# Dummy matmuls at both ends of TensorE's program, and one split of a K group moved ahead of the next projection

## The chip, the cores and the metric

The kernel runs on all 8 cores of one Trainium2 chip, four cores to a die. The cores do not talk to each other: each computes its own 512 rows of the output. The time of a run is the time of its slowest core, in device microseconds (us).

## The reference, cut to what matters

One transformer block on x of shape (2, 2048, 128): a layer norm, then attention with 16 heads of width 8, and beside it a feed-forward part with 8 low-rank experts and top-2 gating.

```python
xn = _layernorm(x)
q = _split_heads(xn @ q_w.T + q_b, 16) / sqrt(8)     # 16 heads x 8
k = _split_heads(xn @ k_w.T + k_b, 16)
v = _split_heads(xn @ v_w.T + v_b, 16)
attn = softmax(einsum('bhqd,bhkd->bhqk', q, k))
attn_out = (attn @ v) @ out_w.T + out_b
logits = xn @ gate_w.T + gate_b                       # 8 experts, top 2
ffn_out = sum over e of gate_e * (relu(xn @ wi.T + bi + (xn @ A_e.T) @ B_e.T) @ wo.T + bo)
out = x + attn_out + ffn_out
```

## The kernel before, in words

A core owns 512 queries and reads all 2048 tokens of its batch, its own 512 first. The tokens come in four groups of 512 (`x0` to `x3`). The order on every engine is written out by hand; each engine runs its own list, and semaphores tie the lists together.

**The front.** SyncE (SP) loads x0, the Q and K weights, x1, and the rest. VectorE (DVE) takes the statistics of group 0, then of group 1, and only then writes the normalised tokens of group 0 (`normalise(0)`). So the arrival of x1 decides when TensorE (PE) can start on x0. Until then PE runs `WARM` dummy matmuls of the identity with itself into `psO`, a bank that real work overwrites later. PE then transposes a group into a bank of `psE` (`fill("x0")`), ScalarE (ACT) copies it to `xnT`, and PE projects it to K (`project(g, wk)`) or, for the core's own group, to Q (`project(NG, wqs)`).

**The split in three.** Scores are bf16 products of float32 values, so K and Q are cut in three bf16 parts, high, middle and low. ACT writes the high part, PE subtracts it in the bank (`take_part(g, n, 0)`), ACT writes the middle part, PE subtracts it (`take_part(g, n, 1)`), DVE writes the low part (`low_part(g, n)`). The groups go in the order 0, Q, 1, 2, 3 (n = 0 to 4); "the second K group" is group 1, "the third" group 2.

**The round trip.** For each finished group SP issues three stores of its parts to scratch in memory (`k_slots`, `q_slots`, L289) and then loads them in another layout into `kM` and `qM` (L302, L298). SP does it in this order: stores of group 0, of Q, of group 1, then the loads of the three, then groups 2 and 3. The first scores of the main loop (`max_scores(0)`, L829) wait for the loads of Q, group 0 and group 1.

**Gating.** DVE computes the expert choice in small steps (L531 to L549). The exponential of it is ACT's (L662), which waits for `lg` (L533), and the high parts of groups 2 and 3 stand behind it in ACT's list.

**The main loop** computes, head by head, row maxima (PE L829, DVE L558), scores (PE L885), exponentials (ACT L714) and the products with V (PE L906).

**The tail.** The last products go into `psO`, ACT copies it in two halves (L722), and eight small matmuls (L945, L948) project the last pair of heads. Between the last products stand the last projections of the earlier heads (`project_pairs`, L915).

Of the kernel before, what the change touches and what calls it, by code (L numbers as in the profile page):

```python
# [28 lines left out]
P = 128  # L29
# [8 lines left out]
NG = S // G  # L38
# [30 lines left out]
VISIT = 3  # L69
FIRST_VISIT, ROWS_BEHIND = 10, 4  # L70
NEB = 3
WARM = 14
Y_STEP = 1
TAIL = NSTEP - STEPS - LEAD + 2
A_AT = {NSTEP - 3: (0, 1), NSTEP - 2: (1, 2)}
# [49 lines left out]
def program(nc, io):  # L125
    with ExitStack() as ctx:
# [4 lines left out]

        ident, ident_bf, minus_bf = sb("ident", [P, P]), sb("ident_bf", [P, P], BF16), sb("minus_bf", [P, P], BF16)
        pack = {name: sb(name, [P, sum(n for _, n in parts_of)]) for name, parts_of in PACKS.items()}

        def weight(name):
# [49 lines left out]
        psM, psE, psO = ps("psM", [P, 2, 2, G]), ps("psE", [P, NEB, G]), ps("psO", [P, TQ])  # L185


        psKQ = [psM[:, g // 2, g % 2, :] for g in range(NG)] + [psO[:]]
# [279 lines left out]
        def _(dve):  # L468
# [28 lines left out]
            def low_part(g, n):  # L497

                if n == 0:
                    dve.wait_ge(loaded["w_qk"], 16)  # L500
                    dve.wait_ge(scaled, 2)
                dve.wait_ge(mid_taken, n + 1)
                dve.tensor_scalar(parts[:, g, 2, :], psKQ[g], qbs[:, 0:1] if g == NG else kb, None, ALU.add).then_inc(lo_ready, 1)  # L503
# [22 lines left out]
            low_part(0, 0)  # L526
            normalise(3)
            low_part(NG, 1)
            dve.wait_ge(bank_read, visit_no["ga1"] + 1)
            dve.wait_ge(loaded["w_rows"], 16)  # L530
            then(dve.tensor_tensor(gate[:], ga[:, :, 0:E], gate_row.unsqueeze(1).broadcast_to([P, GT, E]), ALU.add))  # L531
            then(dve.tensor_reduce(mx[:], gate[:], AX.X, ALU.max))
            dve.tensor_tensor(lg[:], gate[:], bc(mx[:]), ALU.subtract).then_inc(lg_ready, 1)  # L533
            low_part(1, 2)
            dve.wait_ge(ex_ready, 1)
            dve.wait_ge(consts, NCONST)
            then(dve.tensor_reduce(sm[:], ex[:], AX.X, ALU.add))
# [193 lines left out]
        def _(pe):  # L731
            def fill(name):

                i = visit_no[name]
                n = int(name[-1])
                if i >= NEB:
                    pe.wait_ge(bank_read, i - NEB + 1)
                if name[0] == "x":
                    for j in range(GT):
                        pe.wait_ge(xn_ready, n * GT + j + 1)  # L740
                        mm = pe.transpose(bank(i)[:, j * P:(j + 1) * P], xn[:, n * GT + j, :], ident[:])  # L741
                elif name[0] == "g":
                    for j in range(2):
                        t = 2 * n + j
                        mm = pe.matmul(bank(i)[:, j * GA:(j + 1) * GA], xnT[:, t * P:(t + 1) * P], w_ga, start=True, stop=True)
                elif name[0] == "a":

                    pe.wait_ge(am_ready, n + 1)
                    for j in range(GT):
                        mm = pe.transpose(bank(i)[:, j * P:(j + 1) * P], am[n][:, j, :], ident[:])  # L750
                else:
                    for j in range(GT):
                        t = n * GT + j
                        mm = pe.matmul(bank(i)[:, j * D:(j + 1) * D], xnT[:, t * P:(t + 1) * P], wv, start=True, stop=True)
                mm.then_inc(bank_filled, 1)

            def project(g, w):
                pe.wait_ge(bank_read, visit_no[f"x{g % NG}"] + 1)
                pe.matmul(psKQ[g], w, xnT[:, g % NG * G:(g % NG + 1) * G], start=True, stop=False,  # L759
                          skip_group_check=True).then_inc(kq_ready, 1)  # L760
# [9 lines left out]

            pe.wait_ge(consts, 4)

            for _ in range(WARM):
                pe.matmul(psO[:, 0:P], ident[:], ident[:], start=True, stop=True)
            def take_part(g, n, part):

                if part == 0:
                    pe.wait_ge(hi_ready, n + 1)
                    pe.wait_ge(minus_ready, 1)
                else:  # L780
                    pe.wait_ge(mid_ready, n + 1)
                pe.matmul(psKQ[g], minus_bf[:], parts[:, g, part, :], start=False, stop=True,  # L782
                          skip_group_check=True).then_inc(hi_taken if part == 0 else mid_taken, 1)

            fill("x0")
            pe.wait_ge(loaded["w_qk"], 16)
            project(0, wk)
            pe.wait_ge(scaled, 2)
# [10 lines left out]
            fill("x2")  # L799
            take_part(1, 2, 0)  # L800
            fill("x3")
            project(2, wk)
            take_part(1, 2, 1)
            project(3, wk)
            take_part(2, 3, 0)
            fill("v0")
# [104 lines left out]
            def project_pairs(a, b):  # L911

                for j in range(a, b):
                    pe.wait_ge(ctxA_ready, 2 * j // GT + 1)
                    pe.matmul(out_bank[j // (GT - 1)][:, j, :], ctxA[:, j * P:(j + 1) * P], out_w, start=True, stop=True).then_inc(projected, 1)  # L915
# [17 lines left out]
                    project_pairs(*A_AT[t])  # L933
            products(NSTEP // 2 - 2, queries[1])
            project_pairs(2, 3)
            products(NSTEP // 2 - 1, slice(0, TQ))
            project_pairs(3, GT)
            pe.wait_ge(loaded["w_end"], 16)
            for j in range(GT):
                if j % 2 == 0:  # L940
# [55 lines left out]
```

## Time and profile before

| | before |
|---|---|
| median of 3 runs (lowest, highest) | 210.82 us (208.93, 210.91) |
| the profiled execution's own time | 210.29 us |
| its span on the slowest core (core 1) | 208.4 us |
| spans of the 8 cores | 204.1 to 208.4 us |
| PE busy | 191.6 us (92%), 1737 instructions |
| DVE busy | 177.0 us (85%) |
| ACT busy | 165.4 us (79%) |
| POOL busy | 85.2 us (41%) |

The span is the time from the first to the last instruction of a core. The profiled execution took 1.89 us more than its longest span. Start times of rows are counted from the start of the span of the core that the row is from.

A float32 matmul stands in the trace as two MATMUL passes with a weight load (PEld) each, so `x28` on the dummy line are 14 matmuls.

### The profile page before, as it was taken

To read this page: it belongs to the slowest core of one execution; us is meant where nothing else is said; L and a number is where in the kernel's file an instruction comes from. 1 tells how busy PE (TensorE), PEld (TensorE's weight loads), DVE (VectorE), ACT (ScalarE), POOL (GpSimd) and SP (SyncE) were. 2 spreads that over 40 slices of the span, in tenths; PEclk is the share of its full clock that TensorE was granted. 3 is DMA by queue.
4 is the path that set the end of the run, shared out by engine and by line. 5 is a ranking of instruction groups with operands and counts; after the bars stand their busy time and mean duration, and the time that the engine had idled before them with its cause. 6 is when DMAs were issued, how large, how long until landed. Compare 5 with 4: busy or idle time off the path is not lost.

```text
span 208.4 us, 4796 instructions; the slowest of 8 cores (204.1 to 208.4 us)
## 1 busy us (share of the span) xinstructions
PE 191.6 (92%) x1737; PEld 73.8 (35%) x1737; DVE 177.0 (85%) x239; ACT 165.4 (79%) x328; POOL 85.2 (41%) x172
## 2 busy tenths in 40 slices
PE   6589979999899989989998999899899989989992
PEld 6445643245333323323332232233233323322341
DVE  4574769988799999999999999999999999935822
ACT  3038734215899999999999999999999999999962
POOL 1460267345523248217622931572196139212003
PEclk9859999999999999999999999999999999999998
DMA  5841328982032304141330000000000000000001
GB/s 108 199 158 32 88 75 259 286 227 61 5 58 62 92 23 111 39 100 44 86 99 16 4 14 6 1 6 11 0 4 15 4 1 3 15 0 15 4 3 50
DMA packets 12780, 12.43 MB, mean 60 GB/s; under 512 B 2484, under 2 KB 11796, under 8 KB 12756
## 3 DMA queue, kind: packets, MB, share of 16 engines
q1 hardware_dynamic: 11588, 11.88, 21.1%
q8 instruction: 14, 0.23, 0.4%
q0 software_dynamic: 1024, 0.11, 0.4%
q10 hardware_dynamic: 144, 0.13, 0.2%
q14 instruction: 10, 0.08, 0.2%
HBM read 7.16 MB, written 4.19 MB: 54 GB/s over the span
## 4 chain that ended last, share of the span: by engine, by line
PE 73%; DMA 9%; ACT 6%; issue 5%; DVE 3%; POOL 2%; SPq 1%; POOLq 0%; ACTq 0%
PE psO L906 29%; PE psM L829 17%; PE psE L885 12%; DMA qM<-m_rows 3%; DMA x<-in_x 3%; PE psE L854 3%; ACT x L703 2%; PE psM L759 2%; ACT probs L714 2%; DVE pmax L558 2%; DMA k_slots<-parts 2%; PE psE L741 2%; PE psO L861 2%; PE psE L769 2%; POOL qM L437 1%
## 5 line engine op out<-in xcount | busy, mean ns | idle before, releaser
L558 DVE TENSOR_REDUCE pmax<-psM 128x1 f32<-128x1024 f32 x128 | 148.3, 1219 | 5.7 <-PE psM L829 4.7
L714 ACT ACTIVATE probs<-psE 128x512 f32<-128x512 f32 x244 | 130.8, 599 | 4.5 <-PE psE L885 1.7
L906 PE MATMUL psO<-probs,v_aug 128*30 128x256 f32 (+1 forms) x1016 | 81.2, 392 | 4.8 <-ACT x L703 4.6
L885 PE MATMUL psE<-qM,kM 51*128 51x512 bf16 x244 | 50.7, 379 | 1.2 <-ACT probs L714 1.1
L829 PE MATMUL psM<-kM,qM 48*128 48x512 bf16 x256 | 49.9, 386 | 1.4 <-DMA kM<-k_slots 1.3
L437 POOL DMA_DIRECT2D qM<-m_rows x32 | 18.0, 565 | 44.1 <-ACT m_rows L679 43.9
L906 PEld LDWEIGHTS psO<-probs,v_aug 128*30 128x30 f32 x1016 | 19.9, 106 | 39.7 <-issue 26.6
L829 PEld LDWEIGHTS psM<-kM,qM 48*128 48x128 bf16 x256 | 12.3, 92 | 53.1 <-issue 29.3
L885 PEld LDWEIGHTS psE<-qM,kM 51*128 51x128 bf16 x244 | 21.3, 94 | 15.1 <-ACT probs L714 8.3
L403 POOL CAST m_parts<-rowmax 128x4 bf16<-128x4 f32 x16 | 2.9, 182 | 29.1 <-DVE rowmax L564 26.2
L686 ACT ACTIVATE hs<-psE,w_ffn 128x512 f32<-128x512 f32 x6 | 4.0, 686 | 7.7 <-PE psE L854 4.7
L430 POOL TENSOR_TENSOR sums<-x 30x512 f32<-30x512 f32 x6 | 7.8, 1297 | 0.5
L424 POOL TENSOR_TENSOR x<-x 30x512 f32<-30x512 f32 x6 | 7.6, 1259 | 0.5
L425 POOL TENSOR_TENSOR x<-x 30x512 f32<-30x512 f32 x6 | 7.6, 1260 | 0.5
L618 ACT COPY xnT<-psE 128x512 f32<-128x512 f32 x4 | 2.3, 586 | 6.7 <-PE psE L741 6.7
L465 POOL TENSOR_TENSOR xn<-xn 128x128 f32<-128x128 f32 x4 | 1.8, 452 | 14.2 <-ACT xn L726 14.1
L503 DVE TENSOR_SCALAR parts<-psM,w_qk 128x512 bf16<-128x512 f32 x4 | 3.0, 751 | 5.3 <-PE psM L782 5.3
L413 POOL TENSOR_TENSOR hT<-hs 128x512 f32<-128x512 f32 x4 | 5.1, 1268 | 5.8 <-ACT hs L686 5.8
L485 DVE BATCH_NORM_STATS2 stats<-x 128x6 f32<-128x128 f32 x16 | 3.5, 284 | 4.3 <-DMA x<-in_x 4.3
L382 POOL TENSOR_TENSOR am<-ga,mask 128x512 f32<-128x512 f32 x2 | 2.1, 1056 | 11.9 <-DVE mask L541 9.3
L714 ACT ACTIVATE probs<-psM 128x512 f32<-128x512 f32 x12 | 6.8, 636 | 0.0
L854 PE MATMUL psE<-amT,w_ffn 128*128 128x512 f32 x12 | 6.8, 644 | 0.0
(122 smaller groups left out, 165.5 us busy)
## 6 DMA issues: line engine op xcount, KB each, us to landing
kM<-k_slots SPq DMA_DIRECT2D x32, 96.0 KB, 2.7
qM<-q_slots SPq DMA_DIRECT2D x16, 96.0 KB, 2.8
k_slots<-parts SPq DMA_DIRECT2D x4, 336.0 KB, 3.5
x<-in_x SPq DMA_DIRECT2D x4, 256.0 KB, 5.9
k_slots<-parts SPq DMA_DIRECT2D x4, 224.0 KB, 3.5
w_ffn<-in_w_ffn SPq DMA_DIRECT2D x1, 834.0 KB, 9.6
qM<-m_rows POOLq DMA_DIRECT2D x32, 3.0 KB, 1.7
k_slots<-parts SPq DMA_DIRECT2D x4, 112.0 KB, 3.9
```

Source lines behind the costliest of these rows:

```text
L413: pool.tensor_tensor(hT[:, f, :], hs[f % 2][0][:], hs[f % 2][1][:], ALU.add).then_inc(h_ready, 1)
L424: pool.tensor_tensor(group(moved[0], 0), group(src, 0), group(moved[0], 0), ALU.add).then_inc(sums_step, 1)
L425: pool.tensor_tensor(group(moved[1], 0), group(src, 2), group(moved[1], 2), ALU.add).then_inc(sums_step, 1)
L430: pool.tensor_tensor(out[:], group(moved[0], 0), group(moved[1], 0), ALU.add).then_inc(sums_ready, 1)
L437: pool.dma_start(qM[r:r + NPART, h, :].rearrange("n (t q) -> n t q", q=P), m_rows[h % 2][:]).then_inc(rows_loaded[h % 2], 16)
L558: dve.tensor_reduce(pmax[:, h % 2, qt, c:c + 1], psM[:, m % 2, :, :], AX.XY, ALU.max).then_inc(m_done, 1)
L703: act.copy(acc[p % 2], psO[:]).then_inc(acc_saved, 1)
L714: act.activation(probs[:, n % NPB, :], ring(n), ACT.Exp).then_inc(exp_done, 1)
L829: mm = pe.matmul(psM[:, m % 2, half, :], qM[rows, h, qt * P:(qt + 1) * P], kM[rows, h, c * G:(c + 1) * G], start=True, stop=True)
L854: pe.matmul(z_bank(f), lora_b[:, f * P:(f + 1) * P], amT[s][:], start=False, stop=(s == 1), skip_group_check=True).then_inc(z_ready, 1)
L885: pe.matmul(ring(n), kM[rows, h, s * P:(s + 1) * P], qM[rows, h, :], start=True, stop=True).then_inc(scores_ready, 1)
L906: mm = pe.matmul(psO[32 * g:32 * g + VROWS, qs], v_aug[:, key_tile(s, n % 2), h // 2, w0:w0 + VROWS], probs[:, n % NPB, qs], start=first a ...
```

## The change

It has three parts.

1. `WARM` goes from 14 to 18 dummy matmuls ahead of the first transposes, and three more dummies stand between `fill("x0")` and the first projection. They write into the bank that group 3 is projected to later.
2. `take_part(1, 2, 1)`, the second subtraction of group 1, moves ahead of `project(2, wk)` on PE, and `low_part(1, 2)` moves ahead of the three gating steps L531 to L533 on DVE.
3. One dummy each behind the last two `project_pairs`, in the tail.

```diff
-WARM = 14
+WARM, WARM_AGAIN = 18, 3
...
             normalise(3)
             low_part(NG, 1)
+            low_part(1, 2)
             dve.wait_ge(bank_read, visit_no["ga1"] + 1)
             dve.wait_ge(loaded["w_rows"], 16)
             then(dve.tensor_tensor(gate[:], ga[:, :, 0:E], gate_row.unsqueeze(1).broadcast_to([P, GT, E]), ALU.add))
             then(dve.tensor_reduce(mx[:], gate[:], AX.X, ALU.max))
             dve.tensor_tensor(lg[:], gate[:], bc(mx[:]), ALU.subtract).then_inc(lg_ready, 1)
-            low_part(1, 2)
...
-            for _ in range(WARM):
-                pe.matmul(psO[:, 0:P], ident[:], ident[:], start=True, stop=True)
+            def warm(dst, n):
+
+                for _ in range(n):
+                    pe.matmul(dst[:, 0:P], ident[:], ident[:], start=True, stop=True)
+
+            warm(psO, WARM)
+
...
             fill("x0")
+            warm(psKQ[NG - 1], WARM_AGAIN)
             pe.wait_ge(loaded["w_qk"], 16)
             project(0, wk)
...
             fill("x3")
+            take_part(1, 2, 1)
             project(2, wk)
-            take_part(1, 2, 1)
             project(3, wk)
...
             project_pairs(2, 3)
+            warm(psM[:, 0, 1, :], 1)
             products(NSTEP // 2 - 1, slice(0, TQ))
             project_pairs(3, GT)
+            warm(psM[:, 1, 1, :], 1)
             pe.wait_ge(loaded["w_end"], 16)
```

On PE, around the transposes of x3 (L741), before and then with the change. L782 (L787 with the change) is a subtraction, L759 a projection.

```order
L782 MATMUL psM<-parts,minus_bf 128x512 [waits minus_ready,hi_ready]
L741 MATMUL psE<-ident,xn 128x128 [waits xn_ready,bank_read]
L741 MATMUL psE<-ident,xn 128x128 [waits xn_ready] x3
L759 MATMUL psM<-xnT,w_qk 128x512 [waits bank_read]
L782 MATMUL psM<-parts,minus_bf 128x512 [waits mid_ready]
L759 MATMUL psM<-xnT,w_qk 128x512 [waits bank_read]
L782 MATMUL psM<-parts,minus_bf 128x512 [waits minus_ready,hi_ready]
```

```order
L787 MATMUL psM<-parts,minus_bf 128x512 [waits minus_ready,hi_ready]
L741 MATMUL psE<-ident,xn 128x128 [waits xn_ready,bank_read]
L741 MATMUL psE<-ident,xn 128x128 [waits xn_ready] x3
L787 MATMUL psM<-parts,minus_bf 128x512 [waits mid_ready]
L759 MATMUL psM<-xnT,w_qk 128x512 [waits bank_read] x2
L787 MATMUL psM<-parts,minus_bf 128x512 [waits minus_ready,hi_ready]
```

The subtraction that waits for `mid_ready` now stands ahead of both projections.

On DVE, the same place, as one piece of the difference: L503 writes a low part.

```order
 L494 TENSOR_SCALAR xn<-x,mv,rstd 128x128 x3
 L503 TENSOR_SCALAR parts<-psO,qbs 128x512 [waits mid_taken]
-L531 TENSOR_TENSOR gate<-ga,w_rows 128x32 [waits w_rows_loaded,bank_read]
-L532 TENSOR_REDUCE mx<-gate 128x4 [waits link_dve]
-L533 TENSOR_TENSOR lg<-gate,mx 128x32 [waits link_dve]
 L503 TENSOR_SCALAR parts<-psM,w_qk 128x512 [waits mid_taken]
+L532 TENSOR_TENSOR gate<-ga,w_rows 128x32 [waits w_rows_loaded,bank_read]
+L533 TENSOR_REDUCE mx<-gate 128x4 [waits link_dve]
+L534 TENSOR_TENSOR lg<-gate,mx 128x32 [waits link_dve]
 L537 TENSOR_REDUCE sm<-ex 128x4 [waits consts,ex_ready]
```

Group 1's low part now comes ahead of the gating steps and no longer behind them.

On PE, the tail with the change. L776 is the dummy, L912 (L906 before) the products, L921 (L915 before) a projection, L953 (L945 before) the first of the eight last matmuls.

```order
L912 MATMUL psO<-probs,v_aug 30x256 x3
L921 MATMUL psM<-w_ffn,rest 128x128 [waits ctxA_ready]
L776 MATMUL psM<-ident 128x128
L912 MATMUL psO<-probs,v_aug 30x512 [waits exp_done]
L912 MATMUL psO<-probs,v_aug 30x512 x3
L921 MATMUL psM<-w_ffn,rest 128x128 [waits ctxA_ready]
L776 MATMUL psM<-ident 128x128
L953 MATMUL psE<-w_end,x 128x130 [waits last_saved,w_end_loaded]
```

Nothing else changes place; the two L776 rows are new, and the dummies wait for nothing.

## Rows read from the trace of the kernel before

**Rows 1.** Spans and mean granted TensorE clock, cores 0 to 2
```profile
core 0: 207.5 us, clock 0.987
core 1: 208.4 us, clock 0.980
core 2: 205.4 us, clock 1.000
```

**Rows 2.** Chain of waits, core 1, front: start us, us, what
```profile
1.65 5.87 DMA x<-in_x
...
21.65 0.76 DVE parts L503
```

**Rows 3.** Timeline, PE, core 1, front: start us, us, what, [idle before]
```profile
1.59 5.24 PE L774 MATMUL psO<-ident 128*128 128x128 f32 x28 [1.59 <-POOL ident L359]
9.12 1.24 PE L741 MATMUL psE<-ident,xn 128*128 128x128 f32 x4 [2.30 <-DVE xn L494]
11.13 2.05 PE L759 MATMUL psM<-xnT,w_qk 128*128 128x512 f32 x2 [0.77 <-ACT xnT L618]
...
20.37 1.02 PE L759 MATMUL psM<-xnT,w_qk 128*128 128x512 f32 x2
21.23 0.38 PE L782 MATMUL psM<-parts,minus_bf 128*128 128x512 bf16 x1
...
24.92 2.84 PE L754 MATMUL psE<-w_ga_v,xnT 128*128 128x128 f32 x24
...
29.07 0.39 PE L829 MATMUL psM<-kM,qM 48*128 48x512 bf16 x2 [1.31 <-DMA kM<-k_slots]
```

**Rows 4.** Stretches, core 1: us, busy (x) by engine, granted clock, DMA
```profile
6.83:9.12 2.29, 0.00 (x0) 0.00 (x0) 1.54 (x10) 0.00 (x0) 0.20 (x1) 0.95 0.77 155
9.12:11.13 2.01, 1.24 (x4) 0.75 (x5) 1.98 (x12) 0.59 (x1) 1.85 (x13) 0.50 0.90 221
...
15.74:17.00 1.26, 1.26 (x12) 1.19 (x11) 0.00 (x0) 1.22 (x3) 0.00 (x0) 1.00 0.20 37
```

**Rows 5.** Stretch between the dummies and the transposes, core 2
```profile
6.41:8.38 1.97, 0.00 (x1) 0.00 (x1) 1.54 (x10) 0.00 (x0) 0.21 (x1) 1.00 1.08 354
```

**Rows 6.** Timeline, PE, core 2, front
```profile
10.25 1.10 PE L759 MATMUL psM<-xnT,w_qk 128*128 128x512 f32 x2 [0.77 <-ACT xnT L618]
...
18.07 0.38 PE L782 MATMUL psM<-parts,minus_bf 128*128 128x512 bf16 x1
...
26.21 0.39 PE L829 MATMUL psM<-kM,qM 48*128 48x512 bf16 x2 [1.61 <-DMA kM<-k_slots]
```

**Rows 7.** Timeline, PE, core 0, the dummies
```profile
1.59 6.13 PE L774 MATMUL psO<-ident 128*128 128x128 f32 x28 [1.59 <-POOL ident L359]
```

**Rows 8.** Timeline, the DMA queue of SP, core 1
```profile
20.84 1.25 SPq L289 DMA_DIRECT2D q_slots<-parts  x3
...
22.43 1.24 SPq L289 DMA_DIRECT2D k_slots<-parts  x3
```

**Rows 9.** Timeline, DVE, core 1
```profile
20.72 0.19 DVE L531 TENSOR_TENSOR gate<-ga,w_rows 128x32 f32<-128x32 f32 x1
```

**Rows 10.** Timeline, PE and ACT, core 1, tail
```profile
199.58 0.65 ACT L714 ACTIVATE probs<-psE 128x512 f32<-128x512 f32 x1
199.98 0.49 PE L915 MATMUL psM<-w_ffn,rest 128*128 128x128 f32 x2
200.40 1.06 PE L906 MATMUL psO<-probs,v_aug 128*30 128x512 f32 x8
...
201.39 0.49 PE L915 MATMUL psM<-w_ffn,rest 128*128 128x128 f32 x2
...
202.05 0.46 PE L945 MATMUL psE<-w_end,x 128*128 128x130 f32 x2 [0.17 <-ACT x L722]
```

**Rows 11.** Chain of waits, core 1, tail
```profile
202.51 0.22 PE psE L948 x2
```

**Rows 12.** The page's granted clock in 40 slices, core 1
```profile
PEclk9859999999999999999999999999999999999998
```

## The prediction

> **What bounds the kernel now.** The time is that of the slowest core, so the first view is the list of cores: core 1 ends it at 208.4 us with the lowest mean clock, 0.980, while core 2 needs 205.4 us and never leaves full clock [rows 1]. The second is the timeline of TensorE (PE) on both. From the first scores (L829) to the end core 1 takes 208.4 - 29.07 = 179.33 us and core 2 takes 205.4 - 26.21 = 179.19 us [rows 1, 3, 6]. So the main loop costs every core the same, and what a core gains ahead of L829 comes out at its end almost whole. The question is what sets the start of L829.
>
> The chain of waits answers it. The arrival of x1 (issued at 1.65, 5.87 long) [rows 2] lets VectorE (DVE) finish the statistics and write the first normalised tile, which releases PE's transposes. PE had finished its dummies at 1.59 + 5.24 = 6.83 and sat idle 2.30 us until 9.12; then came transposes, 0.77 us of waiting for the copy, and the first projection at 11.13 [rows 3].
>
> The stretches show what that idleness cost. PE ran nothing from 6.83 to 9.12 and the granted clock there was 0.95, so it fell just before the end; from 9.12 to 11.13 it was 0.50, the 1.2 GHz level; from 15.74 on it was 1.00, 2.4 GHz [rows 4]. The same projection takes 2.05 us on core 1 and 1.10 us on core 2 [rows 3, 6]. Core 2's idle stretch was 1.97 us and its clock stayed at 1.00 [rows 5]. From the start of that projection to the second subtraction of group 1, core 1 needs 21.23 - 11.13 = 10.10 us and core 2 needs 18.07 - 10.25 = 7.82 us [rows 3, 6]. **The fall costs core 1 2.28 us.**
>
> **Part 1, the dummies ahead of x0.** Four more matmuls are 8 more passes. A pass at the low level is 6.13/28 = 0.219 us by core 0, whose dummies took longest and so ran low nearly throughout [rows 7]; at the high level it is 2.84/24 = 0.118 us by the float32 passes of the same width at L754 [rows 3]. Core 1 mixed both (5.24 us), so by the end it was at the high level, and 8 passes add 0.94 us (1.75 if low). Its dummies then end at 7.8, and the idle stretch shrinks from 2.30 to 1.35 us, well under the 1.97 us that core 2 came through. They end before 9.12, so the transposes are not delayed there. On a core whose x1 comes early they are, by up to 0.94 us, but such a core is not the slowest: core 2 has 3.0 us in hand.
>
> **The three dummies behind the transposes.** Six passes at the high level are 0.71 us, in the 0.77 us in which PE waits for ACT's copy [rows 3]; and PE is done with its last transpose a little before the copy starts. Cost 0. If the clock is low they are 1.31 us and the projection starts 0.54 us late. The low bound is 0, the high one 0.54; I take 0, since the clock should be up.
>
> So the clock should stay up through the projections: **-2.28 us on core 1**. Bounds: 0 if it falls all the same, -2.28 if it does not.
>
> A rule of the Trainium skill speaks against a gain of this size: "TensorE: Matmul & The Clock Gate", Part 1, tells modellers that the ramp penalty is below 1% of a typical kernel's span. By that rule at most 2.08 us of 208.4 could be won here; the sum would be 0.2 us higher. The trace's own 2.28 us are 1.09% of the span and go by a little beyond it.
>
> **Part 2, the subtraction and the low part.** In the old order the subtraction starts at 21.23, behind a projection that starts at 20.37 [rows 3]. Moved ahead, it starts at 20.37, and the low part, at 21.65 now [rows 2], could start at 21.65 - 0.86 = 20.79. DVE is free at 20.72, where the gating steps now start [rows 9], so with these moved behind it nothing holds it. But the low part only releases three stores, and SyncE's queue is still issuing Q's three until 20.84 + 1.25 = 22.09; group 1's go at 22.43 [rows 8]. So SP is late next, and of the 0.86 us only 22.43 - 22.12 = **0.31 us** remain (0.03 us between two issues). Bounds: 0, if the landing of the stores is set by something else than their issue, and 0.86, if the queue were free; the queue's row decides.
>
> What moves back: project(2) starts one subtraction later (0.38 us by its row at most [rows 3]), and the gating steps start 0.07 + 0.76 = 0.83 us later at most (the 0.07 from 20.72 to 20.79 and the low part's own time [rows 2]). ACT's exponential waits for them, and the high parts of groups 2 and 3, PE's subtractions and the V projections follow it. The V projections end at 24.92 + 2.84 = 27.76 and PE then idles 1.31 us before L829 [rows 3]; pushed by 0.83 they end at 28.59, and L829, 0.31 earlier, is at 28.76. This cover holds by 0.17 us. If it were gone, part 2 would give nothing, no more.
>
> **Part 3, the tail.** The first dummy stands between L915 and the last products. L915 starts at 199.98 and L906 at 200.40; the last exponential was done at 199.58 + 0.65 = 200.23 [rows 10], so PE itself, not the exponential, sets 200.40 and the dummy lies on the path. Its cost is unknown from both sides: 0.22 us, the pace of a two-pass matmul in a series (L948) [rows 11], or 0.42 us, the pace of L915 among products [rows 10]. The second stands behind the last L915 (201.39 + 0.42 = 201.81) and ahead of L945 at 202.05 [rows 10]: a hole of 0.24 us, which takes 0.22 for nothing or 0.42 for 0.18. I take 0.22 for the first, a plain two-pass matmul like L948, and 0.08 for the second: **+0.30 us**, bounds 0 and 0.60 (0 if the passes overlap with the weight loads of the products). There is nothing to be won there: from the fourth slice on all show 9 tenths of clock but the last, which lies behind the last matmul [rows 12].
>
> **Sum for core 1:** -2.28 - 0.31 + 0.30 = -2.29, span 206.1. Core 2 ends at 205.4 - 0.31 + 0.30 = 205.4 or, with the dummies in its way, less than 0.94 above; so core 1, whose x1 is latest, stays the slowest. With the 1.89 us around the span this gives **208.0 us** against 210.29 of the profiled execution, which itself is 0.53 below the median of the runs. The forecast names 208.0 also for the median: with the falls gone the spread that they caused goes too. How late x1 lands on the slowest core is chance: 9.12 against 8.38 and less on others, 0.7 us either way.
>
> **The rivals.**
>
> *One core falls after all (0.16).* The metric takes the worst of eight. If core 1 is mended but one like core 0 keeps its fall, that one sets the end: 207.5 + 1.89 = 209.4 us. For it: cores fell in different places with different idle stretches, so the mending needs all eight. Against: the change lessens idleness in both stretches on each of them.
>
> *The clock falls on the slowest core as before (0.08).* For it speaks that the transposes come at DVE's pace (four in 1.24 us with the clock already low, rows 4), so the filled stretch is still thin. The time would be 210.29 - 0.31 + 0.30 + up to 0.54 = 210.3 to 210.8 us, no change. The Trainium skill has a rule that would bring it about, in "TensorE: Matmul & The Clock Gate", Part 4: the full clock is not engaged by transposes, as they don't count as busy in the same way. By that rule only the dummies hold the clock up; core 2, at 1.000 through its transposes [rows 1], does not decide it.
>
> *Slower: dummies at the low level (0.06).* If the clock is still low when the 36 passes run, they take 36 x 0.219 = 7.88 us and end at 9.47, 0.35 us past 9.12; the three behind cost 0.54; the tail 0.30 to 0.60; the projections run low as before. Even with part 2's 0.31 that is 210.29 + 0.88 to 1.18 = 211.2 to 211.5 us. It decides where the low level lasts beyond about 8.5 us on the core with the latest x1. Core 0 shows that it can last past 7.7 [rows 7]; core 1 itself was up earlier. If a longer low stretch through the projections came on top, as much as another 2 us, the run would be slower by over 1%.
>
> *The change does less than it says (0.04):* the landing of the stores swallows the 0.31 and the tail costs 0.60, which gives 208.6 us with the clock mended.
>
> **From cases to numbers.** My forecast has 0.66. Its own range is 207.0 to 208.9 (0.7 either way for x1, 0.3 for the tail). For 8 in 10 the range also takes in the case of one fallen core at 209.4: 206.9 to 209.6; the two cases at 210.3 and above, 0.14, and the outer edges stay out. One per cent, 2.1 us, is about what a measurement of this kernel tells from no change; 208.0 is 1.1% below 210.29 and 1.3% below the median, so it lies close to that line. Of the forecast's 0.66 I count 0.53 as faster by over 1% and 0.13 within; of the fallen core's 0.16, 0.02 and 0.14; the next rival 0.08 within; the slower one 0.03 within and 0.03 beyond; the last 0.02 faster and 0.02 within. That makes 0.57, 0.40 and 0.03.
>
> **What would show it.** Part 1: a granted clock of 1.00 on all cores from the dummies on, the first projection 1.10 us long with the idle time before it still 0.77 or less, and about 7.8 us from there to the start of the second projection of the old order. Part 2: the stores of group 1 following Q's without a gap, and L829 still ended by the load of kM. Part 3: L912 0.6 us or so behind the projection ahead of it, in place of 0.42. The forecast is wrong if any core shows 0.50 in a slice of the front, if L829 is no longer released by a load, or if the span behind L829 leaves 179.2 to 179.3 us by more than the tail's 0.3.

## The result and the profile after

The changed kernel takes 207.78 us (median of 4 runs, 207.65 to 208.12) against 210.87 us (median of 4, 208.93 to 211.07) for the kernel before: a ratio of 0.990, with a 95% interval of 0.986 to 0.994. The forecast was 208.0 us. A second comparison in the last series gave 0.9905 (0.987 to 0.994). Both intervals leave out 1: it is faster, by about 1%. Ratios and intervals here and below leave out the slow runs (one die over 1% longer than the other at a lower clock, or over 1.5% above the fastest run of the same kernel), while medians and ranges take in all runs, so the two can differ.

The profiled execution took 207.84 us; its slowest core is core 2. The list of cores, which answers to [rows 1]:

```profile
core 0: 205.4 us, clock 0.995
core 1: 205.0 us, clock 0.998
core 2: 205.9 us, clock 0.997
core 3: 205.1 us, clock 0.995
core 4: 204.9 us, clock 0.998
core 5: 204.9 us, clock 1.000
core 6: 205.8 us, clock 0.995
core 7: 204.6 us, clock 0.999
```

The eight cores now take 204.6 to 205.9 us; core 2 of before, which had not fallen, took 205.4. No core is better than the best of before (204.1 us). The change made no core quick; it took away the fallen ones, those that had lost time at the low clock. On the page of core 2 the row of granted clock, against [rows 12]:

```profile
PEclk9999999999999999999999999999999999999998
```

The front of core 2 on PE, which answers to [rows 3] and [rows 6] (L776 are the dummies, L787 the subtractions, L835 the first scores):

```profile
1.59 6.71 PE L776 MATMUL psO<-ident 128*128 128x128 f32 x36 [1.59 <-POOL ident L359]
8.14 0.98 PE L741 MATMUL psE<-ident,xn 128*128 128x128 f32 x4
8.96 0.83 PE L776 MATMUL psM<-ident 128*128 128x128 f32 x6
9.89 1.10 PE L759 MATMUL psM<-xnT,w_qk 128*128 128x512 f32 x2
...
16.01 1.01 PE L741 MATMUL psE<-ident,xn 128*128 128x128 f32 x4 [0.20 <-ACT xnT L618]
16.85 0.38 PE L787 MATMUL psM<-parts,minus_bf 128*128 128x512 bf16 x1
...
19.46 0.39 PE L787 MATMUL psM<-parts,minus_bf 128*128 128x512 bf16 x1 [0.51 <-ACT parts L636]
...
26.21 0.39 PE L835 MATMUL psM<-kM,qM 48*128 48x512 bf16 x2 [1.28 <-DMA kM<-k_slots]
...
27.59 0.39 PE L835 MATMUL psM<-kM,qM 48*128 48x512 bf16 x2
```

The timeline lists no idle time of PE from 1.59 to the first projection, which takes 1.10 us and not 2.05. But the first scores start at 26.21, exactly where core 2 of before had them [rows 6], although its first projection started 0.36 us earlier (9.89 against 10.25). Something behind the projections took that back.

How late DVE writes the first normalised tokens, on core 1 before and on core 2 after:

```profile
8.75 1.09 DVE L494 TENSOR_SCALAR xn<-x,mv,rstd 128x128 f32<-128x128 f32 x4
```

```profile
7.66 1.08 DVE L494 TENSOR_SCALAR xn<-x,mv,rstd 128x128 f32<-128x128 f32 x4
```

**Where the time came from.** To compare cores whose x1 lands at different times I cut the span in four, each piece read off the PE timeline: up to the first projection; from there to the last transpose of x3; from there to the second pair of first scores (where all waits of the front are behind PE); and the rest.

| | core 1 before | core 2 after | difference |
|---|---|---|---|
| to the first projection | 11.13 | 9.89 | -1.24 |
| to x3's last transpose | 9.08 | 6.80 | -2.28 |
| to the second pair of first scores | 10.25 | 10.90 | +0.65 |
| to the end | 177.93 | 178.35 | +0.42 |
| sum | 208.4 | 205.9 | -2.45 |

The second line is the clock's gain, to the hundredth what was forecast. Of the first, 1.09 us is that DVE writes its first tokens at 7.66 and not at 8.75, because x1 landed earlier. That landing differs from core to core in both kernels and the change does not touch it, so this is chance. From there to the projection it is 2.23 us and not 2.38, and the 0.15 is the clock's; core 2 of before, which had not fallen, took 2.24. The third line should have been -0.31 and is a loss. Part of that loss is the choice of cores: core 2 itself took 10.54 us there before. As a mean over the eight cores it was 10.22 us before and 10.20 after: part 2 gained nothing there. The last line's mean went from 177.96 to 178.21, the tail's dummies; what is more on these two cores is spread between cores.

The dummies now stand on the path. The chain of waits of core 2 leads through them (1.59 to 8.30) into the transposes, which start 0.48 us behind DVE's first write where the cores that have to wait for it need 0.37. On core 5, where that write came at 6.57, the dummies last until 8.75 and the transposes start at 8.58, some 1.6 us late. It is not the slowest core (204.9 us), so this cost nothing here.

**The third line, reason one: the gating chain.** On core 1 the first scores are no longer released by any load:

```profile
19.41 0.39 PE L787 MATMUL psM<-parts,minus_bf 128*128 128x512 bf16 x1 [0.51 <-ACT parts L636]
...
24.80 0.39 PE L835 MATMUL psM<-kM,qM 48*128 48x512 bf16 x2
25.63 1.13 PE L769 MATMUL psE<-xnT,w_ffn 128*128 128x512 f32 x2 [0.43 <-ACT v_aug L628]
26.68 0.39 PE L835 MATMUL psM<-kM,qM 48*128 48x512 bf16 x2
```

PE stands 0.51 us for the high part of group 2, on all eight cores; before it stood for it on none. DVE and ACT of core 1 say why:

```profile
17.21 0.75 DVE L503 TENSOR_SCALAR parts<-psM,w_qk 128x512 bf16<-128x512 f32 x1
...
18.32 0.19 DVE L534 TENSOR_TENSOR lg<-gate,mx 128x32 f32<-128x32 f32 x1
```

```profile
18.54 0.23 ACT L662 ACTIVATE ex<-lg 128x32 f32<-128x32 f32 x1 [0.96 <-DVE lg L534]
18.68 1.25 ACT L636 ACTIVATE parts<-psM,w_qk 128x512 bf16<-128x512 f32 x2
```

The gating steps stand behind the low part that was moved ahead of them (17.21 + 0.75), ACT idles 0.96 us for `lg`, and the high part stands behind the exponential. Everything of PE behind it, the V projections too, comes that much later, and the second pair cannot start earlier than 10.05 us behind x3's last transpose. Six of the eight cores show exactly 10.05.

**Reason two: the queue that was to be quick is held.** The queue of SP on core 2, which answers to [rows 8] (start, us of the three issues together), and below it its piece of the chain of waits:

```profile
17.32 1.26 SPq L289 DMA_DIRECT2D q_slots<-parts  x3
18.63 3.10 SPq L289 DMA_DIRECT2D k_slots<-parts  x3
21.77 0.42 SPq L302 DMA_DIRECT2D kM<-k_slots  x1
```

```profile
18.63 0.64 SPq L289
...
19.30 1.96 SPq L289
...
23.18 2.89 DMA kM<-k_slots
```

Group 1's stores do follow Q's without a gap, as forecast (17.32 + 1.26 to 18.63). But the three take 3.10 us and not 1.24: one of them alone took 1.96. On the eight cores the three take 1.95 to 3.10 us, 2.44 in the mean, against 1.25 before, and the longest issue of a core 0.75 to 1.96 where one takes some 0.42. In the list of DMA packets one packet of 16 KiB on a queue of instruction code (q8 in the page's third section) is under way each time, on core 2 from 19.15, for 1.75 us. The kernel before has the same packet later, on core 2 at 21.15, beside a load: the two issues of `qM` (L298) there took 2.35 us, here 0.90.

A second, smaller packet of code also moved there. It has 8 KiB and its own queue (q14 in the same section), and on core 2 it starts at 18.71. In the four kernels without part 2 (before, part 1 alone, part 1 with the wait filled, and the filling alone) it starts 0.65 to 0.99 us behind the first store of group 0. In all those with part 2 it starts 2.8 to 3.3 us behind that store, which on most cores is where group 1's stores stand. Part 2 alone, with the 16 KiB packet out of the way, already has the three issues at 1.61 us in the mean in place of 1.25. That is more than the 0.31 us that part 2 was to bring.

**The tail.** PE on core 2, against [rows 10]:

```profile
197.32 0.49 PE L921 MATMUL psM<-w_ffn,rest 128*128 128x128 f32 x2
197.65 0.39 PE L776 MATMUL psM<-ident 128*128 128x128 f32 x2
197.96 1.06 PE L912 MATMUL psO<-probs,v_aug 128*30 128x512 f32 x8
198.96 0.49 PE L921 MATMUL psM<-w_ffn,rest 128*128 128x128 f32 x2
199.28 0.39 PE L776 MATMUL psM<-ident 128*128 128x128 f32 x2
199.61 0.46 PE L953 MATMUL psE<-w_end,x 128*128 128x130 f32 x2
```

From the projection to the products it is now 0.64 us, before 0.42: the first dummy costs 0.22. From the last projection to L953 it is 0.65, before 0.66: the second costs nothing.

### The profile page after: what moved, and what is told of

Same layout as the page of the kernel before. It is cut to its first block, busy times and chain, and to the rows that moved or that the text cites. A ratio compares the mean times of both kernels' runs of the same rounds, so it can differ in the third digit from the quotient of the medians.

```text
span 205.9 us, 4831 instructions; the slowest of 8 cores (204.6 to 205.9 us)
## 1 busy us (share of the span) xinstructions
PE 191.7 (93%) x1754; PEld 75.1 (36%) x1755; DVE 177.2 (86%) x239; ACT 165.1 (80%) x328; POOL 85.3 (41%) x172
## 4 chain that ended last, share of the span: by engine, by line
PE 67%; DVE 9%; ACT 8%; issue 7%; DMA 3%; SPq 3%; POOL 2%; POOLq 0%; ACTq 0%; DVEq 0%
PE psO L912 25%; PE psM L835 15%; PE psE L891 11%; DVE pmax L558 7%; ACT probs L714 5%; PE psO L776 3%; PE psE L860 3%; ACT x L703 2%; SPq L289 2%; DMA qM<-m_rows 2%; PE psO L867 2%; PE psE L769 2%; DMA kM<-k_slots 1%; PE psO L860 1%; PE psM L759 1%
## 5 line engine op out<-in xcount | busy, mean ns | idle before, releaser
L912 PE MATMUL psO<-probs,v_aug 128*30 128x256 f32 (+1 forms) x1016 | 81.2, 392 | 4.8 <-ACT x L703 4.6
L835 PE MATMUL psM<-kM,qM 48*128 48x512 bf16 x256 | 49.9, 386 | 1.5 <-DMA kM<-k_slots 1.3
L912 PEld LDWEIGHTS psO<-probs,v_aug 128*30 128x30 f32 x1016 | 19.9, 106 | 39.8 <-issue 26.1
L835 PEld LDWEIGHTS psM<-kM,qM 48*128 48x128 bf16 x256 | 12.3, 92 | 53.2 <-issue 29.3
L776 PE MATMUL psO<-ident 128*128 128x128 f32 x36 | 6.7, 373 | 1.6 <-POOL ident L359 1.6
L776 PEld LDWEIGHTS psO<-ident 128*128 128x128 f32 x36 | 6.5, 285 | 1.6 <-POOL ident L359 1.6
L679 ACT CAST m_rows<-psO 12x128 bf16<-12x128 f32 x15 | 3.8, 256 | 3.0 <-PE psO L851 2.9
```

Source lines behind the costliest of these rows:

```text
L776: pe.matmul(dst[:, 0:P], ident[:], ident[:], start=True, stop=True)
L835: mm = pe.matmul(psM[:, m % 2, half, :], qM[rows, h, qt * P:(qt + 1) * P], kM[rows, h, c * G:(c + 1) * G], start=True, stop=True)
L912: mm = pe.matmul(psO[32 * g:32 * g + VROWS, qs], v_aug[:, key_tile(s, n % 2), h // 2, w0:w0 + VROWS], probs[:, n % NPB, qs], start=first a ...
```

## The experiments

Every kernel is compared with the kernel before on the same chip; those of one series share its runs (medians 210.34, 210.64 and 209.79 us in the three series). In the profiles every core with a mean clock of 0.992 or less had a stretch at the 0.50 level in its first 40 us, and no core from 0.994 up had one. "Fallen" is therefore a core at 0.992 or less: 108 of 232 cores of the kernel before in the first series, at least one in each of its 29 runs. "Far fallen" is one below 0.985, 39 of these 232. The expectations name the theories by letters. A: a load of PE's instruction code holds the queue, so that part 2 gives nothing. B: the prediction's. C: the wait ahead of the first scores is a second place where the clock falls. D: the gating steps set the 10.05 us.

**Part 1 alone.** Against the kernel before:

```diff
-WARM = 14
+WARM, WARM_AGAIN = 18, 3
             fill("x0")
+            warm(psKQ[NG - 1], WARM_AGAIN)
```

> Only part 1 of the change: 18 dummy matmuls and three more, all else as before. Theory A (code load): the 28 more TensorE instructions of the seven dummies bring a 16 KiB code load forward by about 2 us, and SyncE's issue of group 1's stores is held while it runs, with part 2 or without it; the moved subtraction and low part then give nothing, and this kernel takes 207.5 us (the changed kernel's 207.78 less 0.22 for the tail), with an issue of over 1 us among the stores of group 1 or the first loads on most cores. Theory B (the prediction's): part 2 is worth 0.31 us and the tail dummies 0.22 to 0.30, so that without both the time is 207.8 to 207.9 us. In both the clock stays at 1.00 on all cores in the front.

Measured: 208.19 us (10 runs), ratio 0.9947 (0.9897 to 0.9996). Both expectations missed it: six runs took 207.18 to 208.29 and four 210.0 to 211.78, and these four each had a far fallen core. Two of the six (208.08 and 208.29) had one at 0.992. Only the run of 211.78 us was profiled, so where the clock fell in the other five is not shown. Its core 0 (the three others of its die took 204.5 to 205.1 us), PE, and then its stretches (us, busy and count for PE, PEld, DVE, ACT, POOL, granted clock, DMA):

```profile
26.12 0.61 PE L835 MATMUL psM<-kM,qM 48*128 48x512 bf16 x2 [2.82 <-DMA kM<-k_slots]
```

```profile
22.95:26.12 3.17, 0.35 (x5) 0.18 (x4) 0.38 (x4) 0.82 (x3) 2.75 (x4) 0.98 0.59 155
26.12:29.20 3.08, 3.08 (x6) 0.70 (x6) 1.23 (x1) 0.00 (x0) 3.08 (x2) 0.50 0.36 97
29.20:36.20 7.00, 7.00 (x20) 2.75 (x18) 4.84 (x4) 1.86 (x3) 1.32 (x2) 0.50 0.98 296
```

The front was saved and the clock fell in the next hole, the wait ahead of the first scores: PE idle for 2.82 us, then 10 us at the low level. From the second pair to the end this core needs 181.29 us, the others 177.8 to 178.3. The hole is that long because the issues of group 0 and of Q were both held:

```profile
14.69 3.02 SPq L289 DMA_DIRECT2D k_slots<-parts  x3
17.76 2.77 SPq L289 DMA_DIRECT2D q_slots<-parts  x3
```

The two took 1.28 and 1.25 us on core 0 of before. Only the second stands beside the 16 KiB packet (17.98, for 1.26 us); beside the first is the 8 KiB one (15.37, for 0.55 us).

**Parts 1 and 2, without the tail.** Against the changed kernel:

```diff
-            warm(psM[:, 0, 1, :], 1)
-            warm(psM[:, 1, 1, :], 1)
```

> The changed kernel without its two tail dummies. The first one lies on the path: from the start of the second to last L915-type projection to the last products it should be 0.42 us again and not 0.64, and the time 0.22 us less than the changed kernel, 207.5 to 207.6 us. Rival: the dummies hold something up in the tail, and without them it stays at 207.8.

Measured: 207.52 us (8 runs, 207.0 to 207.88), ratio 0.9913 (0.9876 to 0.9949); no core of 64 fallen. On core 0 it is 0.42 us again from the projection to the last products, and from the second pair to the end it is 177.92 us in the mean, 0.29 less than with the tail's dummies. As expected. Part 2, which shortens nothing in the mean, thus goes with a clock that does not fall a second time: 6 of 10 runs had a fallen core with part 1 alone, none of these 8 and none of the 11 of the changed kernel. PE's idle time ahead of the first scores is 0.63 to 2.82 us, mean 1.36, with part 1 alone, and 0.30 in the mean here.

**Wide dummies.** 16 of the 18 front dummies become 4 of 512 columns: the same passes of the array in 48 fewer instructions. Against the kernel without tail:

```diff
-            warm(psO, WARM)
+            def warm_wide(dst, n):
+                for _ in range(n):
+                    pe.matmul(dst[:, 0:G], ident[:], ident[:].unsqueeze(1).broadcast_to([P, GT, P]), start=True, stop=True)
+            warm_wide(psO, WARM // GT)
+            warm(psO, WARM % GT)
```

> As e2, but 16 of the 18 first dummies become four matmuls of 512 columns (the identity read four times over), the same time on TensorE with 48 instructions fewer. Theory A (code load): the 16 KiB load starts 48 TensorE instructions later, that is 2.5 us or more after 19.2, the stores of group 1 go out in 1.25 us, and the slowest cores gain 0.3 to 0.8 us against e2: 206.8 to 207.2 us. Rival (the long issue has nothing to do with TensorE's instruction count, but with the stores themselves being issued without a pause behind Q's): the long issue stays where it is, at the first or second store of group 1, and the time is e2's.

Measured: 207.88 us (10 runs), ratio 0.9922 (0.9889 to 0.9955). The code packet went away from the stores, as expected: it starts at 25.5 us or later on every core, 8.5 to 17.6 us behind x3's last transpose, and group 1's stores take 1.55 us in the mean, with the 8 KiB packet still beside them. The time did not follow, so the expectation of it missed. All eight cores show 10.05 us to the second pair (one 10.06). PE of the slowest core, core 3 (L793 subtraction, L841 first scores):

```profile
20.28 0.39 PE L793 MATMUL psM<-parts,minus_bf 128*128 128x512 bf16 x1 [0.52 <-ACT parts L636]
...
26.50 1.13 PE L769 MATMUL psE<-xnT,w_ffn 128*128 128x512 f32 x2 [0.43 <-ACT v_aug L628]
27.56 0.39 PE L841 MATMUL psM<-kM,qM 48*128 48x512 bf16 x2
```

So the held queue can cost only the cores that it pushes beyond 10.05 (core 2 by 0.85, core 6 by 0.33 in the profile after). That the gating chain sets the 10.05 is tested below.

**Part 2 alone.** Against the kernel without tail:

```diff
-WARM, WARM_AGAIN = 18, 3
+WARM, WARM_AGAIN = 14, 0
```

> Only part 2 of the change, with the 14 dummies of before. Theory A (code load): the load lies as in the kernel before, about 3.1 us behind the second subtraction of group 1, at the first loads; the stores go out at once, 0.31 us earlier, but the gating steps, 0.74 us later, now end the wait of the first scores on the quick cores, so that from the old place of the subtraction to the second pair of first scores it takes 9.03 us or more, against 9.19 on average before: a gain of 0.1 to 0.2 us, 210.6 us, the same as before. Theory B (the prediction's): 0.31 us, 210.5. Both: the clock falls on several cores as before. A gain of over 1 us would speak against both.

Measured: 208.94 us (10 runs, one of them 230.47), ratio 0.9979 (0.9943 to 1.0014), no difference that can be told. Every run has a fallen core; in the nine runs that enter the ratio it is 29 of 72 cores, 3 of them far, against 87 and 26 of 192 before. In the profile cores 0, 4 and 7 fell, all in the front. Part 2 does not mend the front. From x3's last transpose to the second pair of first scores it is 10.16 us in the mean, 0.06 less than before. That the median lies 1.4 us below the one of before is not explained.

**Part 1 and the second hole filled.** If C holds, the time is 207.5 without falls whatever fills the wait ahead of the first scores. So part 2 is left out and six dummies stand in that wait instead. Against part 1 alone:

```diff
             fill("v3")
+            warm(psM[:, 0, 0, :], 6)
```

> e1 with six dummies more, behind the V projections, in TensorE's wait for the first scores. In the profile of e1 core 0 waited 2.82 us there, its clock fell at 26.0 and stayed low for 10 us, and the part from the second pair of first scores to the end took 181.3 us in place of 177.9. Theory C (the wait ahead of the first scores is a second place where the clock falls, and the worth of part 2 is that its later gating steps shorten that wait): with the wait filled no core shows a mean clock under 0.994, no run is over 208.5 us, and the median is 207.3 to 207.7. Rival (the falls of e1 come from disturbance by other cores, not from the wait): runs of 210 us stay about as frequent as e1's five in ten. Second rival: the six dummies are too long where the loads come early and cost up to 0.5 us: 207.9 with a tight spread.

Measured: 207.66 us (4 runs, 207.58 to 208.05), ratio 0.984 (0.976 to 0.992), no core of 32 fallen. On core 1 the dummies reach to the scores, which then wait for nothing:

```profile
23.90 1.50 PE L776 MATMUL psM<-ident 128*128 128x128 f32 x12
25.34 0.39 PE L836 MATMUL psM<-kM,qM 48*128 48x512 bf16 x2
```

With the wait merely filled no core fell, but 4 runs are few against the 6 of 10 that had a fallen core with part 1 alone. The time is that of parts 1 and 2 (207.52, in another series) to 0.14 us.

**The high part ahead of the exponential.** If D holds, this shortens the 10.05 us. Against the wide dummies, in ACT's list:

```diff
+            high_part(2, 3)
             act.wait_ge(lg_ready, 1)
             act.activation(ex[:], lg[:], ACT.Exp).then_inc(ex_ready, 1)
-            high_part(2, 3)
```

> e3 with the high part of group 2 ahead of ScalarE's exponential of the gating. Theory D (in the changed kernel the gating steps, moved back on VectorE, hold that high part, and from x3's last transpose to the second pair of first scores all cores take the same 10.05 us because of it): the interval is no longer 10.05 but 9.3 to 9.6, the wait of 0.51 us ahead of the subtraction is gone, and with the code load out of the way the time is 207.0 us, 0.5 less than e2. Rival (the loads of the K rows end the wait at about the same time anyway): the interval stays at 9.9 to 10.1, now with TensorE idle in front of the first scores, and the time stays 207.5.

Measured: 207.77 us (4 runs: 207.03, 207.25, 208.29, 210.32), ratio 0.983 (0.974 to 0.991), and not the 207.0 that was expected. PE no longer waits for the high part, here on core 5:

```profile
18.02 1.88 PE L759 MATMUL psM<-xnT,w_qk 128*128 128x512 f32 x4
19.82 0.39 PE L793 MATMUL psM<-parts,minus_bf 128*128 128x512 bf16 x1
```

Cores 4, 5 and 7 reach the second pair in 9.46 to 9.49 us and not 10.05, which shows that the gating chain was what set 10.05. But the wait ahead of the scores is back, and with it the fall. Core 6, where from the second pair to the end it takes 180.84 us:

```profile
26.05 0.39 PE L841 MATMUL psM<-kM,qM 48*128 48x512 bf16 x2 [1.46 <-DMA kM<-k_slots]
```

```profile
24.59:26.05 1.46, 0.00 (x0) 0.03 (x1) 0.07 (x1) 0.67 (x2) 1.39 (x3) 1.00 0.19 40
26.05:27.87 1.82, 1.82 (x7) 0.61 (x8) 1.23 (x2) 0.00 (x0) 1.82 (x2) 1.00 0.30 82
27.87:34.70 6.83, 6.83 (x18) 2.56 (x18) 4.85 (x4) 1.86 (x3) 3.94 (x3) 0.50 0.90 271
```

The clock here fell 1.82 us behind the end of the idle time, when PE was busy again. Core 0 of the same run fell too, 0.44 us behind a longer wait:

```profile
26.42 0.39 PE L841 MATMUL psM<-kM,qM 48*128 48x512 bf16 x2 [2.61 <-DMA kM<-k_slots]
```

There the clock was low for 3.41 us only (26.86 to 30.27), and from the second pair to the end it took 178.63 us.

**Part 1 in halves.** The kernel without tail with only the four more dummies, and with only the three behind the transposes:

```diff
-WARM, WARM_AGAIN = 18, 3
+WARM, WARM_AGAIN = 18, 0
```

> e2 without the three dummies between the transposes and the projection (18 and 0). If the three are needed, some cores show a mean clock of 0.987 or lower and the median rises to 208.5 or more; if the four more ahead of the transposes do it alone, it stays at 207.5 with all cores at 0.994 or above. I expect the second on most runs, with a fall on one core in eight at the most: median 207.6.

```diff
-WARM, WARM_AGAIN = 18, 3
+WARM, WARM_AGAIN = 14, 3
```

> e2 with 14 dummies ahead of the transposes as before and the three behind them. On core 1 of the kernel before the clock had fallen at 8.9, ahead of the transposes, so three dummies behind them cannot help such a core: some cores at 0.980 to 0.987, those of core 0's, 5's and 7's kind mended; median 208.3 us. If the three alone were enough, 207.5.

Measured: 208.37 us (207.59 to 212.11) and 208.41 us (207.51 to 210.78), 4 runs each, ratios 0.985 both. With the four more alone 3 of 32 cores are fallen, one of them far (0.976, in the run of 212.11 us); with the three alone 4 of 32, one far. The kernel before had 32 of 56 in this series. The bad runs were not profiled, so where these cores fell is not shown, in the front or in the wait ahead of the scores. Either half does most of the work and neither seems to do all; four runs don't tell which is more.

**Both holes closed.** The high part ahead of the exponential (with the wide dummies and without the tail's, as in the kernel above), and three or six dummies ahead of the first scores. With three:

```diff
             fill("v3")
+            warm(psM[:, 0, 0, :], 3)
```

> e6 with three dummies in front of the first scores. In e6 the quick cores needed 9.46 us from x3's last transpose to the second pair of first scores, in place of 10.05, but two cores fell in that wait (26.86 and 27.87, after 1.46 us of idle TensorE on one) and cost 3 to 4 us. Theory C+D: the three fill 0.64 us of it, no core shows less than 0.99, the interval is 9.5 to 9.9 and the time 207.1 us, 0.7 below the changed kernel of the same call (0.22 of it the tail). Rival: three are too few, one core in some runs shows 0.984 or less and those runs are at 209 to 211.

> As e9 with six. The wait is filled past the arrival of the quickest loads, so that the interval is 10.2 us on them as in e5, and what e6 won is given back; no core falls. 207.5 us, 0.3 below the changed kernel. Rival: the slowest core is one whose loads come late and is not held up by six, so that the time is e9's or better, 207.1.

> The changed kernel itself, beside the two above on one chip: 207.8 us, no core under 0.99.

Measured: 207.40 us (206.92 to 207.95) with three, 207.42 (207.28 to 207.67) with six, 6 runs each, no core fallen; the changed kernel itself beside them 208.01 (207.56 to 208.16, 7 runs). The 207.1 that was expected with three did not come. The ratios to the kernel before are 0.9888 (0.9853 to 0.9924), 0.9889 and 0.9905. So both versions beat both kernels by the median, the changed one by 0.6 us, but the intervals overlap, and 0.25 of the 0.6 is the tail's dummies left out. What taking the high part forward could give is spent by the dummies: from x3's last transpose to the second pair it is 10.17 us in the mean with three and 10.29 to 10.35 with six, where 9.46 was shown to be possible.

**The filling alone, on the kernel before.** If the wait ahead of the first scores were a second place of falling in the kernel before too, filling it should have helped:

```diff
             fill("v3")
+            warm(psM[:, 0, 0, :], 6)
```

> The kernel before with six dummies in front of the first scores and nothing else of the change. e4, part 2 alone, took 208.94 against 210.34. Theory C (the worth of part 2 is that it shortens the wait in front of the first scores and so keeps the clock up there): the filled wait does the same without part 2: cores fall in the front as before (0.987, 1.5 to 2.3 us), but none shows 0.984 or less for a second fall, and the median is 208.9 to 209.3. Rival (part 2 is worth what it is worth through its earlier stores): 210.3, the same as the kernel before.

Measured: 209.84 us (10 runs), ratio 1.0009 (0.9979 to 1.0038): a miss. 29 of 80 cores are fallen, 6 of them far, against 59 and 11 of 128 before in the runs that enter the ratio. In the profile cores 0, 3, 6 and 7 fell, all of them in the front; core 3:

```profile
8.85 1.10 PE L741 MATMUL psE<-ident,xn 128*128 128x128 f32 x4 [1.05 <-DVE xn L494]
10.72 1.83 PE L759 MATMUL psM<-xnT,w_qk 128*128 128x512 f32 x2 [0.77 <-ACT xnT L618]
```

So the second hole costs the kernel before nothing that can be told, and it showed as a danger only when part 1 was added alone or the high part was taken forward.

## Why the prediction was right, and where it was not

- **Part 1, -2.28 us: right in mechanism and size.** The piece from the first projection to x3's last transpose went from 9.08 to 6.80 us on the slowest core. The clock is up on every core, the first projection takes 1.10 us, and from it to the subtraction's old place it is 16.85 + 0.86 - 9.89 = 7.82 us. In 88 cores of 11 runs of the changed kernel none was fallen. One argument for it was weak, though: an idle stretch "well under the 1.97 us that core 2 came through" proves nothing, since cores 0, 5 and 7 of before stood only 1.15, 1.30 and 0.88 us ahead of the transposes and fell all the same, at 10.8, 10.1 and 10.6 us. Which of the two fillings saves which core stays open.
- **The three dummies, cost 0: right.** From the transposes' start to the projection it is 1.75 us on core 2, on the clean core 2 of before 10.25 - 8.38 = 1.87. Not forecast was that the first row of dummies now reaches to the transposes even on the slowest core (1.59 + 6.71 = 8.30): the eight added passes brought 6.71 - 5.24 = 1.47 us and not 0.94, so more passes ran at the low level than on core 1 of before, some of it chance between cores. The prediction let the dummies delay a core with an early x1 by up to 0.94 us; on core 5 it was some 1.6. Neither cost anything that shows.
- **Part 2, -0.31 us: the step that failed.** It gained 0.02 us in the mean over the cores, and on the slowest core the piece is 0.65 longer than on core 1 of before (0.36 longer than on core 2 itself). Two sentences of it were wrong. "SP is late next" took 1.24 us for the three issues from [rows 8], and in the new place they took 2.44 in the mean, 1.61 even without part 1. And the cover of the gating steps was put at 0.17 us from their own delay of 0.83 on PE's V projections; PE does not wait there but some 5 us ahead of the first scores, and what is set by it is the second pair, behind L769, not the first scores. I followed the chain to L829 only and took its first pair as the end of the front. "L829 still ended by the load of kM" holds on core 2 and not on cores 1, 3, 4 and 7.
- **"If it were gone, part 2 would give nothing, no more"**: that is what happened in the mean. What was missed is that part 2 seems to have another worth. Part 1 alone leaves a wait of up to 2.82 us, and the clock fell in six of its ten runs, in that wait in the one that was profiled; part 2's later V projections fill most of the wait. The prediction looked at a second fall only in the front.
- **The tail, +0.30: mis-sized a little.** The first dummy costs 0.22 as taken, the second 0 and not 0.08. Together 0.22 on core 2; by the means of all cores it is 0.25 to 0.29.
- **x1's landing** was named as chance of 0.7 us either way, and on the slowest core DVE's first write came 1.09 us earlier. With 0.15 us that the high level gave up to the projection, which the sum had left out, this made up for part 2. So that the total, 207.8, is so near to 208.0 is in part luck: -2.45 us was measured between the two slowest cores, -2.29 forecast, and without the early landing it would have been -1.36.
- **The rivals.** None of them came. No core fell, the dummies ended at 8.30 us on the slowest core and at 8.75 on the last, ahead of the 9.12 of before. On the rule of the Trainium skill in "TensorE: Matmul & The Clock Gate", Part 4, that transposes do not engage the full clock, nothing here decides. By Part 1 of the same page of the Trainium skill the ramp penalty is below 1% of a typical kernel's span. The 2.28 us of core 1 are 1.09% of its span and go a little beyond. On the three other cores of before that fell, the piece behind the first projection was 8.25 to 8.49 us and not 6.80, 0.7 to 0.8%, which agrees. The fall ahead of the scores cost 181.29 against 177.9 us, 1.6% of that core's span; it is no ramp at the start, and for such a fall the measurement stands.

Open: how an instruction load would hold another engine's DMA issue. Shown is that the two coincide on every core and that the hold goes when fewer PE instructions move the packet away. Not shown is the mechanism, nor whether it is the only one: group 0's stores took 2.26 us on core 5 of the kernel without tail, where no packet of code was under way. Nor is it known why part 2 alone had a median of 208.94.

## What to carry to other kernels

A clock that falls on some of eight cores costs the whole kernel what it adds to the slowest core, and its cure is worth the most where the spans of clean and fallen cores differ in the kernel before; read them there first. Once one hole is filled, look at the next wait behind it, since a filled hole changes when queues and loads come and the fall can move there. When a step is moved ahead of another, follow the one that is pushed back to the first engine that waits for it, not to the place that you expect to be the bound.

## What the runs showed of the hardware

- **Packets of instruction code and held DMA issues come together.** The 16 KiB packet took 0.9 to 1.75 us, and the longest issue of SP beside it took 0.75 to 1.96 us in the profile after where one takes some 0.41 (1.24/3). Group 1's three stores took 1.24 us with no packet beside them, 1.61 in the mean with the 8 KiB one (part 2 alone), 1.65 to 2.54 with the 16 KiB one (part 1 and the filled wait) and 2.44 in the mean with both. The 16 KiB packet starts 2.0 to 2.5 us behind x3's last transpose after the change, 4.0 to 4.6 before it, 2.0 to 2.8 with part 1 alone, and 8.5 or more with the wide dummies, although SP's own list is the same in all: so its place follows PE's instructions. The Trainium skill, "Runtime: NRT & Kernel Launch", section "Instruction fetch mechanics", says that they come in 16 KiB blocks over the engine's own DMA queue, mostly hidden. The size of the packets on q8 agrees, that of q14's, 8 KiB, does not. No wait of PE stands beside the load here, a held issue on SP's queue does.
- **What a fall costs goes with how long the level stays low.** In the front it was 3.41 us low for 1.45 to 1.69 us lost (cores 5, 0 and 7 of before) and 6.83 for 2.28 (core 1). Ahead of the scores, counted from the second pair to the end against 177.9, it was 6.83 low for 2.9 lost and 10.24 for 3.4; of the third, 3.41 low, more than half lay ahead of the second pair, and 0.7 was lost behind it.
- **The length of one idle stretch does not tell who falls.** Ahead of the scores the clock fell behind 2.82, 2.61 and 1.46 us of idleness. It stayed up behind 1.97 (core 7 with the three dummies alone), 1.82 (core 7 with part 1 alone) and 1.28 (core 2 after the change).
